# A decoder layer: bfloat16 marks of eight token tiles at a time, and residual rows loaded during the last state-space row

### What is the reference?

```python
x = x + mamba(layernorm(x))        # state-space block, one sequence after another
x = x + long_conv(ctx, ctx, layernorm(x))
x = x + experts(layernorm(x))

# mamba
zxbcdt = einsum('btd,pd->btp', x, W_in)                      # 2192 columns
xBC = silu(conv4(zxbcdt[..., 1024:2176])); dt = softplus(...)
h_t = h_(t-1) * exp(dt * A) + dt * outer(x_t, B_t); y_t = h_t @ C_t + D * x_t
y = y * silu(z); y = y * rsqrt(mean(y * y) + eps) * norm_w
out = einsum('bti,di->btd', y, W_out)

# long_conv: 32 groups of 8 positions over the 512 features as time
kv = k_i * v_j; y = causal_conv(kv, ssm_kernel) + kv * D; out_j = sum_i y_ij * q_i

# experts: 12 choices, 2 of them taken for each token, 4 of the 12 pass the token through
probs = softmax(x @ classifier.T); idx = top_k(probs + bias, 2)
out = sum_e w_e * (silu(x @ gate_e.T) * (x @ up_e.T)) @ down_e.T + x * w_zero
```

### What was edited?

- **Start.** `pad_kernels` is gone: its work is put into `mamba`'s queues. Row 0's `x`, `a_log` and the first piece of `W_in` are loaded first.
- **W_out.** Its eight pieces get places of their own (in `ysum`, `yz`, `sq`, part of one `xc`, `toep`) and are loaded with `W_in`. Three are split in row -1, five in row 0; ScalarE scales as it rounds, so there is no separate scaling on VectorE. The broadcast of the running sums into `mix` in row -1 no longer waits for `W_out`.
- **Last row.** VectorE instead of GpSimd makes `yz_lo`, GpSimd adds the squares one step later, and TensorE's output projection runs one step further behind the products.
- **Handover.** `x2`, `ke` and `toep` are allocated for both blocks. When row 15's projection is done, 15 DMAs load the residual rows of sequences 0 to 14, each into the 8 partitions b, b+16, ...; `ke` and `toep` of the first two groups follow. Sequence 15 is stored and loaded in halves. The first group's convolution starts ahead of its query.
- **Marks.** 8 pairs at a time in bfloat16: one comparison for the tile (8x72), one for the place (8x128), and two products with the token number's two parts (`worth`), whose matmuls give 144 columns. All of it is on VectorE; the tile's expert numbers are made on GpSimd.

```diff
-        wout_loaded = [sem(f"wout_loaded{half}") for half in range(2)]
-        norm_loaded, wout_scaled = sem("norm_loaded"), sem("wout_scaled")
+        wout_loaded = [sem(f"wout_loaded{k}") for k in range(KI)]
...
+            sp.dma_start(xt[:], io["x"][0].rearrange("(t p) d -> p t d", p=P)).then_inc(x_loaded, 16)
+            sp.dma_start(nega[:], over(io["a_log"], 0, [[0, P], [0, TT], [1, NH]])).then_inc(const_loaded, 16)
+            a, b = pieces[0]
+            sp.dma_start(raw_in[0], io["w_in"][:, :, a:b]).then_inc(in_loaded[0], 16)
...
-            sp.dma_start(nega[:], over(io["a_log"], 0, [[0, P], [0, TT], [1, NH]])).then_inc(const_loaded, 16)
...
-                    sp.wait_ge(out_low, KI)
                     sp.wait_ge(in_low, len(pieces))
...
-            load_x(0)
...
-                sp.dma_start(raw_out[:, ks, :], io["w_out"][:, ks, :]).then_inc(wout_loaded[half], 16)
+            for k in range(KI):
+                sp.dma_start(raw_out[k], io["w_out"][:, k, :]).then_inc(wout_loaded[k], 16)
...
-            store(BATCH - 1)
-            hold(sp, stored, 16 * BATCH, sp_held)
+
+            sp.wait_ge(proj, ROUNDS * BATCH)
+            sp.wait_ge(keep["padded"], 64)
+            rows = io["x1"].rearrange("(h j) b d -> j h b d", j=GROUP)
+            for b in range(BATCH - 1):
+                sp.dma_start(keep["x2"][b::BATCH, :, :], rows[:, :, b, :]).then_inc(keep["x1_most"], 16)
+            for u in range(2):
+                load_ke(sp, io, keep, u, u)
+                load_toep(sp, io, keep, u, u)
+            for t in range(TT):
+                hold(sp, fin, TT * (BATCH - 1) + t + 1, sp_held)
+                sp.dma_start(io["x1"][t * P:(t + 1) * P, BATCH - 1, :], xr[:, t, :]).then_inc(keep["last_stored"][t], 16)
+            for t in range(TT):
+                hs = slice(t * NG // TT, (t + 1) * NG // TT)
+                hold(sp, keep["last_stored"][t], 16, sp_held)
+                sp.dma_start(keep["x2"][BATCH - 1::BATCH, hs, :], rows[:, hs, BATCH - 1, :]).then_inc(keep["x1_last"][t], 16)
...
+            def add_squares(n, k):
+
+                pool.wait_ge(yhi_ready, 2 * (KI * n + k + 1))
...
-                        low(n, k)
+                        if ahead:
+                            low(n, k)
+                            add_squares(n, k)
+                        elif k > 0:
+                            add_squares(n, k - 1)
...
-            def split_out():
-                for k in range(KI):
-                    act.wait_ge(wout_scaled, k + 1)
-                    nc.scalar.copy(wt["out_hi"][:, k, :], raw_out[:, k, :]).then_inc(out_high, 1)
-
-                act.wait_ge(out_low, KI)
+            def split_out(k):
+                act.wait_ge(norm_loaded, 16)
+                act.wait_ge(wout_loaded[k], 16)
+                nc.scalar.activation(wt["out_hi"][:, k, :], raw_out[k], ACT.Copy, scale=normw[:, k:k + 1]).then_inc(out_high, 1)
...
+                    if isinstance(n, int) and n == 0:
+                        if k <= OUT_EARLY:
+                            act.wait_ge(out_low, OUT_EARLY + k)
+                        if k + OUT_EARLY < KI:
+                            split_out(k + OUT_EARLY)
+                    if not ssm and k >= KI - OUT_EARLY:
+                        split_out(k - (KI - OUT_EARLY))
...
-            def split_out():
...
-                    nc.vector.tensor_scalar(raw_out[:, k, :], raw_out[:, k, :], normw[:, k:k + 1], None, ALU.mult).then_inc(wout_scaled, 1)
...
-                    nc.vector.tensor_tensor(wt["out_lo"][:, k, :], raw_out[:, k, :], wt["out_hi"][:, k, :].bitcast(F32),
-                                            ALU.subtract).then_inc(out_low, 1)
...
+            def split_out(k):
+
+                dve.wait_ge(out_high, k + 1)
+                nc.vector.scalar_tensor_tensor(wt["out_lo"][:, k, :], raw_out[k], normw[:, k:k + 1],
+                                               wt["out_hi"][:, k, :].bitcast(F32), ALU.mult, ALU.subtract).then_inc(out_low, 1)
...
+            def low(n, k):
+
+                dve.wait_ge(yhi_ready, 2 * (KI * n + k) + 1)
+                nc.vector.tensor_tensor(yz_lo[:, k % 2, :], yz[:, k % 2, :], yz_hi[:, k % 2, :].bitcast(F32),
+                                        ALU.subtract).then_inc(ylo_ready, 1)
...
+                    if isinstance(n, int) and n == 0 and k == 0:
+                        dve.wait_ge(out_low, OUT_EARLY)
+                    if k == 0 and not ahead:
+                        rms_rest(n - 1)
+                        finish(n - 1)
...
-                    if k == 0 and late:
+                    if not ahead and k > 0:
+                        low(n, k - 1)
...
+                    if isinstance(n, int) and n == 0 and k + OUT_EARLY < KI:
+                        split_out(k + OUT_EARLY)
...
+                if not ahead:
+                    low(n, KI - 1)
...
+                if not ssm:
+                    for k in range(OUT_EARLY):
+                        split_out(k)
...
-                    pe.wait_ge(out_low, KI)
+                if isinstance(n, int) and n == 0:
+                    pe.wait_ge(out_low, max(k + 1, OUT_EARLY))
...
-                    if ssm and k > 0:
+                    if ssm and ahead and k > 0:
                         out_proj(n, k - 1)
+                    if not ahead and k > 1:
+                        out_proj(n, k - 2)
                 if ahead:
                     round_of(m, ROUNDS - 1, load)
+                else:
+                    out_proj(n, KI - 2)
...
+def load_ke(eng, io, keep, h, u):
+    gb, ke = GROUP * BATCH, keep["ke"]
+    eng.dma_start(ke[:, u, :, 0:gb], io["ctx"][h]).then_inc(keep["ke_loaded"][u], 16)
+    eng.dma_start(ke[:, u, :, gb:], io["ctx"][h][:, :, 0:EXT * BATCH - gb]).then_inc(keep["ke_loaded"][u], 16)
+
+
+def load_toep(eng, io, keep, h, u):
+    eng.dma_start(keep["toep"][:, u, :], over(io["padded"][h], 1, [[1, P], [1, DM]])).then_inc(keep["toep_loaded"][u], 16)
...
-            for g, (a, b) in enumerate(NORMS):
-                act.dma_start(x2[:, a:b, :], io["x1"].rearrange("(h j) b d -> (j b) h d", j=GROUP)[:, a:b, :]).then_inc(x1_loaded[g], 16)
+            squares(0, 0, 0)
...
+                    if lb == 1 and h == 0:
+                        turn_q(0, 0)
...
-        DEEP = 4
+        AT_ONCE, DEEP = 8, 2
...
+        is_place = sb("is_place", [P, DEEP, AT_ONCE, P], BF16)
+        is_tile = sb("is_tile", [P, DEEP, AT_ONCE, TILES], BF16)
+        worth = sb("worth", [P, DEEP, AT_ONCE, 2, TILES], BF16)
...
+            tileno = number[0:1, 0:TILES]
+            total, one = tilee[:, 0, :], tilee[:, 1, :]
+            pool.wait_ge(ends_ready, 1)
+            nc.gpsimd.tensor_scalar(total, tileno, ends[0:1, 0:1], None, ALU.is_ge).then_inc(tile_step, 1)
+            for e in range(1, NR - 1):
+                nc.gpsimd.tensor_scalar(one, tileno, ends[0:1, e:e + 1], None, ALU.is_ge).then_inc(tile_step, 1)
+                pool.wait_ge(tile_step, 2 * e)
+                nc.gpsimd.tensor_tensor(total, total, one, ALU.add).then_inc(tile_step, 1)
+                pool.wait_ge(tile_step, 2 * e + 1)
...
+                g, u, i = q // AT_ONCE, q // AT_ONCE % DEEP, q % AT_ONCE
+                if i == 0:
+                    pe.wait_ge(marked_at, MARKS * (g + 1))
+                nc.tensor.matmul(table[:, 0:2 * TILES], is_place[:, u, i, :], worth[:, u, i, :, :].rearrange("p w t -> p (w t)"),
+                                 start=q == 0, stop=q == TOPK * NG - 1).then_inc(table_mm, 1)
...
-            flat_token = token[:].rearrange("p k h -> p (k h)")
-
-            assert done == PLACED, done
-            for q in range(TOPK * NG):
-                if on_gpsimd(q):
-                    continue
-                wait_for(dve, table_mm, q - DEEP + 1)
-                nc.vector.tensor_scalar(is_place[:, q % DEEP, :], number[:], place_p[:, q:q + 1], None, ALU.is_equal).then_inc(marked_place, 1)
-                nc.vector.tensor_scalar(is_tile[:, q % DEEP, :], number[:, 0:TILES], place_t[:, q:q + 1], flat_token[:, q:q + 1],
-                                        ALU.is_equal, ALU.mult).then_inc(marked_place, 1)
...
+            then(nc.vector.tensor_copy(place_b[:], place_p[:]))
+            then(nc.vector.tensor_copy(tile_b[:], place_t[:]))
+
+            def against(numbers, keys, g, n):
+
+                a, b = numbers[:, 0:n], keys[:, g * AT_ONCE:(g + 1) * AT_ONCE]
+                return over(a, 0, [list(a.ap[0]), [0, AT_ONCE], [1, n]]), over(b, 0, [list(b.ap[0]), [1, AT_ONCE], [0, n]])
+
+            for g in range(BATCHES):
+                u = g % DEEP
+                wait_for(dve, table_mm, AT_ONCE * (g - DEEP + 1))
+                nc.vector.tensor_tensor(is_tile[:, u, :, :], *against(number_b[:], tile_b[:], g, TILES), ALU.is_equal).then_inc(marked_at, 1)
+                nc.vector.tensor_tensor(is_place[:, u, :, :], *against(number_b[:], place_b[:], g, P), ALU.is_equal).then_inc(marked_at, 1)
```

(136 more changed lines are left out.)

75 lines of the change are left out of this document (28 added, 47 removed).

### What did one profiled run look like?

One profiled execution on the slowest core, in us unless ns is written; L12 is line 12 of the kernel. 1 busy time (PEld: TensorE's weight loads), 2 busy tenths in 40 slices (PEclk: granted clock), 3 DMA queues, 4 the chain that ended last, 5 costly groups with the idle time before them and its releaser, 6 DMA issues. The chain is left out here.

```text
span 1756.7 us, 30384 instructions
## 1 busy us (share of the span) xinstructions
PE 1532.1 (87%) x8720; PEld 1117.2 (64%) x8721; DVE 1164.3 (66%) x2321; ACT 896.7 (51%) x2052; POOL 916.0 (52%) x1101
## 2 busy tenths in 40 slices
PE   4699999999999999999955988999998838999983
PEld 4688887887888878888733555666665636444431
DVE  4788877789777788777735899888996673000000
ACT  3666776666767666776714433554334351322221
POOL 0144344444444444444445888787877216566653
PEclk9899999999999999999967999999999855999997
DMA  5222212222222222122235221222333184444442
GB/s 181 85 99 99 93 57 97 98 99 92 87 79 97 99 98 92 57 96 98 87 104 178 51 55 46 69 69 73 88 99 108 54 250 179 72 75 77 77 78 42
DMA packets 104505, 164.01 MB, mean 93 GB/s; under 512 B 30208, under 2 KB 56832, under 8 KB 104128
## 3 DMA queue, kind: packets, MB, share of 16 engines
q1 hardware_dynamic: 86224, 126.39, 22.2%
q0 software_dynamic: 9376, 19.55, 6.4%
q10 hardware_dynamic: 8784, 16.78, 2.6%
HBM read 125.91 MB, written 35.74 MB: 92 GB/s over the span
## 5 line engine op out<-in xcount | busy, mean ns | idle before, releaser
L1414 PE MATMUL conv_whole<-kv,toep 128*128 128x512 f32 x640 | 350.7, 630 | 24.1 <-DVE prods L1300 24.1
L819 PE MATMUL ring<-xn_hi,win_hi 128*128 128x256 f32 x1088 | 322.1, 296 | 3.3 <-DVE xn_lo L605 2.6
L819 PE MATMUL ring<-xn_lo,win_hi 128*128 128x256 f32 x1088 | 308.4, 283 | 0.0
L819 PE MATMUL ring<-xn_hi,win_lo 128*128 128x256 f32 x1088 | 308.0, 283 | 0.0
L377 POOL TENSOR_TENSOR yz<-ysum,zs 128x256 f32<-128x256 f32 x128 | 100.8, 787 | 312.4 <-DVE ysum L712 312.4
L618 DVE SCALAR_TENSOR_TENSOR xc<-xraw,convw,xc 128x256 f32<-128x256 f32 x384 | 235.8, 679 | 0.0
L1416 PEld LDWEIGHTS conv_half<-kv,toep 128*128 128x128 f32 x640 | 123.8, 194 | 157.9 <-issue 157.9
L819 PEld LDWEIGHTS ring<-xn_hi,win_hi 128*128 128x128 f32 x1088 | 207.7, 191 | 20.1 <-issue 13.8
L819 PEld LDWEIGHTS ring<-xn_lo,win_hi 128*128 128x128 f32 x1088 | 208.5, 192 | 0.7
L819 PEld LDWEIGHTS ring<-xn_hi,win_lo 128*128 128x128 f32 x1088 | 207.5, 191 | 0.0
L487 ACT ACTIVATE mix<-mix,cum_neg 128x256 f32<-128x256 f32 (+1 forms) x512 | 183.7, 442 | 2.4 <-POOL mix L398 2.0
(11 more groups left out here) (254 smaller groups left out, 3341.0 us busy)
## 6 DMA issues: line engine op xcount, KB each, us to landing
mix<-sums SPq DMA_DIRECT2D x64, 768.0 KB, 5.8
xt<-in_x SPq DMA_DIRECT2D x16, 512.0 KB, 3.6
xr<-in_x SPq DMA_DIRECT2D x16, 512.0 KB, 3.6
x<-xr SPq DMA_DIRECT2D x16, 512.0 KB, 2.8
ke<-in_ctx SPq DMA_DIRECT2D x32, 256.0 KB, 4.1
toep<-padded SPq DMA_DIRECT2D x32, 256.0 KB, 3.8
xn<-xn_b ACTq DMA_DIRECT2D x32, 256.0 KB, 2.0
out<-x SPq DMA_DIRECT2D x32, 256.0 KB, 3.6
```

What stands on the lines that cost most here:

```text
L819: mm = nc.tensor.matmul(out, l[a], r[b], start=i == 0, stop=i == len(pairs) - 1)
L1414: nc.tensor.matmul(yw[lb][:], toep[:, u, (lb - mb) * P:(lb - mb + 1) * P], kv[:, u, mb, 0:WB], start=mb == 0, stop=mb == lb)
```

### What were the times without the change?

| | value |
|---|---|
| median of 3 runs | 1758.73 us |
| profiled execution | 1758.42 us, span 1756.7 us |
| TensorE (PE) busy | 1532.1 us, 87% of the span |
| VectorE (DVE) busy | 1164.3 us, 66% |
| ScalarE (ACT) busy | 896.7 us, 51% |
| GpSimd (POOL) busy | 916.0 us, 52% |
| DMA | 164.01 MB, mean 93 GB/s |
| mean granted clock of TensorE | 0.943 of full speed |

### Faster or slower?

Run time went up by 1.6%.

The changed kernel takes 1788.60 us (median of 4 runs, 1784.64 to 1791.97) against 1758.76 us (1758.65 to 1760.62) for the kernel before: ratio 1.0164, 95% interval 1.0147 to 1.0181. It is slower by 1.6%. Its profiled execution took 1787.79 us with a span of 1784.6 us, 27.9 us more than before, though TensorE is busy for 1506.8 us instead of 1532.1.

The account below looks back on a forecast made before the run. The prediction took the stage between the borders as bound by TensorE, with gains where TensorE waits: 5 + 8 + 3 + 17 + 9 = 42 us off 1758.7 gives 1717 us, between 1700 and 1732 with 8 chances in 10.

Parts of the forecast that it names:

- the last row: Last state-space row: TensorE idles 1.5 us in 10; one more step between product and projection gives about 3 us.
- the marks: Marks for 64 pairs: eight batches take 23 to 25 us instead of 31; gain at most 10, taken as 9.
- the start: Kernel start: with x loaded first, VectorE's first statistics wait until about 10.5 us instead of 15.61, saving 5 us.
- the split of `W_out`: From 44 to 80 us, TensorE waits while VectorE works on W_out; about 8 us of that go.
- the handover: Last state-space row to long convolution: 30 us become about 13, saving 17; early loads fit beside the last row.
- The step that failed: Handover: the fifteen early loads need some 22 us at the old rate and fit beside the last row.
- The rival that came true: Handover: 8-partition DMAs, 16 apart, at a third of the rate; 8 MB take 65 us, kernel 1770; slower: 0.03.

### Why was the prediction wrong?

The forecast was 1717 us, a gain of 42 us out of five parts; the measured time is 1788.6, a loss of 30. Two parts came out near their size (the last row and the marks), two smaller than forecast (the start and the split of `W_out`), and the largest, the handover from the state-space block to the long convolution, with the wrong sign. The handover is counted here from the last row's final sum to the first product of the long convolution: 31.7 us before, 81.8 us in the changed kernel.

**The main cause.** The fifteen early loads of the residual rows run at 101 GB/s instead of some 360, because each writes to 8 partitions that lie 16 apart. By that rate they need 78 us for 7.9 MB, where the last state-space row offers 22; they hold SyncE's program for 59.6 us, and behind them wait the store of the last row's result and the end of the block. With the loads made as in the kernel before and all the rest of the change kept, the kernel took 1730.24 us, 0.9819 of the time before; with the whole change 1.0164.

**The step that failed** is the sentence that the fifteen loads "need some 22 us at the old rate and fit beside the last row". The rate was taken from loads of another shape, over all 128 partitions. Kernels that differ from the changed one only in these loads separate two factors. First, the number of partitions in a load goes with the number of busy engines: the DMA share was 0.53 with 8 partitions, 16 apart or 4 apart, and 1.01 with 15. Secondly, the partitions' place decides whether these engines are fast: 8 partitions 16 apart were filled at 101 GB/s, the same source rows into 8 partitions 4 apart at 204, and 15 neighbouring partitions, from source rows that are neighbours too, at 105. All 128 partitions, beside the same busy last row, were filled at 373 to 380. So neither the 32 KB between the source rows nor the work beside the loads is the cause. That the engines wait for a way into SBUF that they share is what these rates suggest; no trace shows it directly.

The Trainium skill, page DMA: Bandwidth & Descriptors, section Why a DMA increments its semaphore by 16 and not by 1, says that a DMA uses the largest number of engines up to 16 that divides the slowest dimension of both its sides; that is 8 for 8 partitions. The trace agrees with this rule: a share of 0.53. The Trainium skill, page SBUF — State Buffer, section Door 1: The DMA port swizzle, assigns partitions to 16 ports of 27.2 GB/s by certain bits of their number. As estimates from that page, 8 partitions 16 apart reach 4 ports and 109 GB/s (measured 101), 8 partitions 4 apart reach 8 ports and 218 GB/s (204), 15 neighbours from a multiple of 16 reach 4 ports and 109 GB/s (105). The two rates at 4 ports agree. The 204 GB/s stay under the estimate, but they are also 24.1 GB/s for each busy engine, where an engine reaches 22.9 while `W_in` is loaded, so this run does not tell a limit of 8 ports from one of 8 engines. The estimate of 109 GB/s could have been made before the run.

**The rival that came true.** The prediction named this mechanism as its strongest way to a slower kernel, at a third of the rate and 65 us for the data, and gave 3 in 100 to any slower kernel. The size was good (78 us); the chance had nothing under it, since no row of the kernel before showed a load of that shape. It also assumed a handover 25 us longer than before, with the other gains lost, and came to 1770 us. That sum does not come out: 1758.7 + 25 is 1784. The measured 1788.6 is near that by luck, for two errors cancel: the other gains, 22 us, were kept, and the handover grew by 50 us and not by 25. Beside the lower rate, `ke`, `toep` and the store wait behind the loads in one program. As an estimate, the data alone would end at about 954 us (78 us after the first issue at 876.18), and 10.0 us pass from the first statistic to the first product; that makes 964 of the measured 978.8, and some 15 us are left for the order of the issues. No run changes that order alone.

**The handover without the slow loads: 17 us forecast, 5 to 8 measured.** With the loads made as in the kernel before, the handover fell from 31.7 to 23.6 us, and with early loads over all 128 partitions to 26.4. The forecast put 13 us to the way of the last sequence: a hop through memory, two statistics, the norm and one query. With the early loads over all 128 partitions it took 20.1 us: 10.1 from the store's issue to the first statistic and 10.0 from there to the first product. The reload of all rows, to which most of the 30 us before was put down, was not what the first statistic waited for. The timeline of the kernel before shows ScalarE behind its own issues:

```profile
912.12 13.60 ACTq L1223 DMA_DIRECT2D x<-x  x5
...
925.77 0.63 ACT L1168 ACTIVATE scratch_b<-x 128x512 f32<-128x512 f32 x1 [22.92 <-issue]
```

It took 13.60 us to issue its five loads, and its first statistic started then, at 925.77 us, although the rows for it had landed 4.0 us after their issue.

**The start: 5 us forecast, 3.2 measured.** VectorE's first statistics wait for the constants, as the prediction said, but until 12.45 us and not 10.5.

**The split of `W_out`: 8 us forecast, 3.6 measured.** By the start of row 1's projection 5.8 us had been saved; 2.2 of these were gone again by row 14. The four other kernels share this part of the program, and their traces give the spread: the same stages gained 3.5 to 6.7 us in them, and 1.8 to 2.6 us were lost again after row 1's projection began. The moved work of `W_out` in row 0 may be the cause of the loss, for in the window from 80 to 100 us VectorE is busy for 18.1 of 20 us (16.4 before); but no run isolates it, and TensorE, 20.0 us busy in that window before, was so for 16.5 to 20.0 us in the five traces with nearly the same loss.

**The last row: 3 us forecast, 3.7 measured. The marks and what lies ahead of them: 9 us forecast, 9.4 measured** (1.5 and 7.9). The eight batches of marks took 22.0 us against the forecast 23 to 25. In bfloat16 the operations on two tensors were hardly quicker for an element than in float: 1.22 us for 1024 elements, against 1.01 us for a float product of 768. Only the one with a scalar is quicker, 0.36 us for 576.

### What carries over to other kernels?

Before a load is moved or cut, look at which partitions one DMA writes to, not only at its bytes: a cut by sequence, which fills 8 partitions 16 apart, moved its data at 101 GB/s, where loads over all 128 partitions moved theirs at 358 to 367. A load that is "in the background" is not, if the same queue must later issue something that the end of the block waits for; and an engine that issues large loads can be held for a good part of their transfer before its next instruction (13.6 us for five loads of 8.4 MB). When a rival mechanism would turn all gains into a loss and no row bears on its rate, give it a real chance, or keep the load's shape as it was measured.

### What was not expected of the hardware?

The DMA share is no measure of work done: a share of 0.53 went with 101 GB/s and with 204 GB/s, 1.01 with 105 GB/s and 1.02 with 373. Of the fifteen loads of 512 KB in the changed kernel, the issue of one took from 0.6 to 8.6 us, 4.9 in the middle. And loads over all 128 partitions lost nothing beside a fully busy TensorE: 373 GB/s with 10.00 of 10 us busy, against 358 to 367 in the kernel before with TensorE idle or nearly so.
